# An early-fusion transformer layer with a routed expert stage: loads regrouped at the start, three steps reordered later

## The diff under test

At the start: the class token, the bias and the positions come as one array of 101 rows of 2 x 256, loaded by SP behind patches and text of pair 0; the constants come in two parts, the first with the identity and the rotary tables; ACT issues the projection weights and the other small ones. Patches have two buffers, and pair 1 is embedded right behind pair 0, with its additions and statistics ahead of pair 0's rotary step. The projection weights are split in two halves, the constants are cast in two groups, and the head selector is made by ACT. The first score block stands ahead of the third turn of pair 0.

```diff
-            for dst, src, done in ((C[:, :], consts, const_in), (wq_raw[:, :, :], w_qkv, wq_in), (rw_sb[:, :, :], router_w, rw_in),
-                                   (rb_sb[:, :], router_b.broadcast_to((128, E)), rb_in), (wo_sb[:, :, :], w_o, wo_in),
-                                   (b1_all[:, :, :], b1, b1_in)):
-                sp.dma_start(dst, src).then_inc(done.sem, 16)
+            sp.dma_start(pos_parts[0:PR, :, :], pos).then_inc(pos_in.sem, 16)
+            sp.dma_start(C[:, 0:NFIRST], consts[:, 0:NFIRST]).then_inc(first_consts_in.sem, 16)
             load_patches(1)
+            sp.dma_start(C[:, NFIRST:], consts[:, NFIRST:]).then_inc(const_in.sem, 16)
             load_text(1)
...
-            for u in range(2):
-                act.dma_start(cls_b_sb[TAILS * u:TAILS * u + 1, :], cls_b[0:1, :]).then_inc(cls_in.sem, 16)
-                act.dma_start(cls_b_sb[TAILS * u + 1:TAILS * u + EMB, :], cls_b[1:2, :].broadcast_to((EMB - 1, D))
-                              ).then_inc(cls_in.sem, 16)
-            for u in range(2):
-                act.dma_start(pos_sb[TAILS * u:TAILS * u + EMB, :], pos).then_inc(pos_in.sem, 16)
+            for dst, src, done in ((wq_raw[:, :, :], w_qkv, wq_in), (rw_sb[:, :, :], router_w, rw_in),
+                                   (rb_sb[:, :], router_b.broadcast_to((128, E)), rb_in), (wo_sb[:, :, :], w_o, wo_in),
+                                   (b1_all[:, :, :], b1, b1_in)):
+                act.dma_start(dst, src).then_inc(done.sem, 16)
...
-            dve.wait_ge(pos_in.sem, pos_in.at(0, 2))
-            dve.wait_ge(cls_in.sem, cls_in.at(0, 4))
-            for u in range(2):
-                rows = slice(TAILS * u, TAILS * u + EMB)
-                dve.tensor_tensor(pos_sb[rows, :], pos_sb[rows, :], cls_b_sb[rows, :], ALU.add).then_inc(pos_ready.sem, 1)
+            dve.wait_ge(pos_in.sem, pos_in.at(0, 1))
+            dve.tensor_tensor(pos_sb[0:PR, :], pos_parts[0:PR, 0, :], pos_parts[0:PR, 1, :], ALU.add).then_inc(pos_ready.sem, 1)
...
+            low_weights(0)
             normed(0, h[0], xn, mv, rstd, xn_done, rsqrt1)
+            low_weights(1)
             low_xT(0)
+            embedding(1)
+            first_moments(1)
+            cast_constants(((ident, "ident"), (identb, "ident"), (ident_x, "ident_x"), (mask_main, "mask_main"),
+                            (mask_main_x, "mask_main_x"), (mask_tail, "mask_tail")))
+            for t in range(3):
+                rotary(0, t)
...
-            for t in range(3):
-                rotary(0, t)
-            embedding(1)
-            first_moments(1)
             project_out(-1)
...
             embed(0, True)
+            embed(1)
+            pe.wait_ge(first_consts_in.sem, first_consts_in.at(0, 1))
+            turn_xn(0)
+            pe.wait_ge(w_ready.sem, w_ready.at(0, 2))
+            for t in range(3):
+                project(0, t)
```

```diff
                 if i == PAIRS - 1:
-                    gather_early()
+                    clear_early()
                 second_norm(i)
+            gather_early()
             low_x2(PAIRS - 1)
...
             route_logits(PAIRS - 1)
+            route_counts(PAIRS - 1)
             pick_early()
-            route_counts(PAIRS - 1)
             pick_last()
```

```diff
-            with pool.Fori(0, last) as g:
-                gather_x(g + 2, of_tile(g + 2))
-                gather_h(g + 1, of_tile(g + 1))
+            def store(g):
                 pool.wait_ge(out_done.sem, out_done.before(g))
...
+            with pool.Fori(0, last - 1) as g:
+                gather_x(g + 2, of_tile(g + 2))
+                gather_h(g + 1, of_tile(g + 1))
+                store(g)
+            store(last - 1)
```

More of the change, by code:

```diff
@@ L59 @@
 _at = 0
-for _name, _n in (("ident", 128), ("ident_x", 128), ("mask_main", MAIN), ("mask_main_x", MAIN), ("mask_t_main_x", MAIN), ("mask_tail", S), ("mask_t_main", S), ("mask_t_tail", TAIL), ("cos", 4 * 8), ("sin", 4 * 8),
+for _name, _n in (("ident", 128), ("cos", 4 * 8), ("sin", 4 * 8), ("ident_x", 128), ("mask_main", MAIN), ("mask_main_x", MAIN),
+                  ("mask_t_main_x", MAIN), ("mask_tail", S), ("mask_t_main", S), ("mask_t_tail", TAIL),
                   ("before", 128), ("head_rows", H), ("expert_m8", E), ("valid", 3), ("pad_place", 3),
@@ L65 @@
 NCONST = _at
+NFIRST = COLS["sin"][1]
 def constants():
@@ L122, in before, with build @@
         return self.at(rnd, 0)
-def build(nc, patches, txt, w_emb, cls_b, pos, w_qkv, w_o, router_w, router_b, w1, b1, w2, b2, consts, slots, out):
+def build(nc, patches, txt, w_emb, pos, w_qkv, w_o, router_w, router_b, w1, b1, w2, b2, consts, slots, out):
     rows_x = nc.dram_tensor("rows_x", (NTOK + 1, 2 * D), F16).ap()
@@ L173, in build @@
         head_sel = sb("head_sel", [128, H, 128], F16)
-        cls_b_sb = sb("cls_b_sb", [128, D])
-        pos_sb = sb("pos_sb", [128, D])
+        pos_parts = sb("pos_parts", [128, 2, D])
+        pos_sb = pos_parts[:, 0, :]
         wq_h = sb("wq_h", [128, 2, 3 * D], F16)
@@ L263, in build @@
         wq_raw = spare[:, 0:6 * D].rearrange("p (k n) -> p k n", k=2)
+        patch_of = [patch_sb[:, :, :], spare[:, 2 * H * S:2 * H * S + KP * PR].rearrange("p (k n) -> p k n", k=KP)]
         P32 = spare[:, 0:2 * H * S].rearrange("p (u h q) -> p u h q", u=2, h=H)
@@ L286, in build @@
         passed = sig("passed", 1)
+        first_consts_in = sig("first_consts_in", 1, 16)
         const_in = sig("const_in", 1, 16)
         emb_w_in = [sig(f"emb_w_in{n}", 1, 16) for n in range(3)]
-        cls_in = sig("cls_in", 4, 16)
-        pos_in = sig("pos_in", 2, 16)
+        pos_in = sig("pos_in", 1, 16)
         wq_in = sig("wq_in", 1, 16)
@@ L295, in build @@
         b1_in = sig("b1_in", 1, 16)
[L296 to L299, removed]
+        const_ready = sig("const_ready", 13)
+        heads_ready = sig("heads_ready", 1)
+        split_h = sig("split_h", 2)
+        w_ready = sig("w_ready", 2)
+        pos_ready = sig("pos_ready", 1)
         filled = sig("filled", 9)
         filled_too = sig("filled_too", 6)
-        patches_in = sig("patches_in", 1, 16)
+        patches_in = [sig(f"patches_in{n}", 1, 16) for n in range(2)]
         txt_in = [sig(f"txt_in{p}", 4, 16) for p in range(PAIRS)]
@@ L387, in build @@
         every = {
-            "sync": [passed, const_in, wq_in, wo_in, rw_in, rb_in, b1_in, patches_in, *txt_in, h_out, rows_out, *w1_in, *w2_in, *b2_in, first_in, second_in, idx_in, slots_in, early_in],
+            "sync": [passed, first_consts_in, const_in, pos_in, *patches_in, *txt_in, h_out, rows_out, *w1_in, *w2_in, *b2_in, first_in, second_in, idx_in, slots_in, early_in],
             "gpsimd": [cleared, idx_x_ready, idx_h_ready, idx_out_ready, filled_too, rsqrt1, rsqrt2, pack_lo, xn_done, xn2_done, x2_lo],
-            "scalar": [*emb_w_in, cls_in, pos_in, xT_hi, kT_tail, v_ready, pack_hi, qT_ready, mT_ready, exp_done, ot_odd, oT_ready, x2_hi,
-                       x2T_ready, ew_hi, gT_ready, sig_done, split_h],
+            "scalar": [*emb_w_in, wq_in, wo_in, rw_in, rb_in, b1_in, xT_hi, kT_tail, v_ready, pack_hi, qT_ready, mT_ready, exp_done, ot_odd, oT_ready, x2_hi,
+                       x2T_ready, ew_hi, gT_ready, sig_done, split_h, heads_ready],
             "vector": [const_ready, w_ready, pos_ready, xT_lo, emb_added, ln1, rope, qk_ready, kT_ready, max_done,
@@ L423, in emb_bank @@
         def emb_bank(p):
-            return (PV if p else X)[0:PR, 0, 0:D]
+            return (X, SC[1], PV, PV)[p][0:PR, 0, 0:D]
         def token_rows(dram, img, lo, n):
@@ L456, in load_patches @@
             def load_patches(i):
-                sp.wait_ge(emb_ready.sem, emb_ready.before(i))
-                sp.dma_start(patch_sb[:, :, :], patches[bass.ds(i, 1)].rearrange("a p k n -> p (a k) n")
-                             ).then_inc(patches_in.sem, 16)
+                if i > 1:
+                    sp.wait_ge(emb_ready.sem, emb_ready.at(i - 2, 1))
+                sp.dma_start(patch_of[i % 2], patches[bass.ds(i, 1)].rearrange("a p k n -> p (a k) n")
+                             ).then_inc(patches_in[i % 2].sem, 16)
             def load_text(i):
@@ L597, in low_pack, with clear_early @@
                                        ).then_inc(pack_lo.sem, 1)
+            def clear_early():
+                pool.wait_ge(emb_ready.sem, emb_ready.at(PAIRS - 1, 1))
+                pool.memset(Xg[:, :, :], 0.0).then_inc(cleared.sem, 1)
             def gather_early():
-                pool.wait_ge(emb_ready.sem, emb_ready.at(PAIRS - 1, 1))
                 pool.wait_ge(early_in.sem, early_in.at(0, 1))
@@ L603, in gather_early @@
                 pool.wait_ge(rows_out.sem, rows_out.at(PAIRS - 2, 4))
-                pool.memset(Xg[:, :, :], 0.0).then_inc(cleared.sem, 1)
                 pool.wait_ge(cleared.sem, cleared.at(0, 1))
@@ L700, in _ @@
                     ).then_inc(out_done.sem, 16)
-            pool.wait_ge(x_in.sem, x_in.at(last + 1, 2))
```

(90 more changed lines are left out.)

## The computation

```python
emb = concat([cls, patches @ w.T + b]) + pos          # 37 rows of 256
h   = concat([emb, txt])                              # 165 rows
h   = h + attention(layernorm(h))                     # 16 heads of 16, rotary, causal, W_qkv, W_o
x2  = layernorm(h)
e   = argmax(softmax(x2 @ router_w + router_b))       # one of 8 experts per row
a, g = split(x2 @ w1[e] + b1[e])                      # 2 x 1024
h   = h + (a * sigmoid(g)) @ w2[e] + b2[e]
```

## The kernel as it stood

| | |
|---|---|
| time, median of 3 runs | 354.16 us (351.77 to 355.36) |
| the profiled execution, its own time | 355.26 us |
| its span in the profile | 353.0 us |
| mean granted PE clock | 0.892 |
| PE busy | 280.4 us, 79% |
| DVE busy | 201.7 us, 57% |
| POOL busy | 158.0 us, 45% |
| ACT busy | 143.1 us, 41% |
| chain that ended last | PE 59%, DVE 12%, DMA 11%, issue 7%, POOL 4% |
| in that chain, pos_sb<-in_pos (DMA) | 4% |
| in that chain, id_list<-ids,place (DMA) | 3% |

### Profiler output for the unedited kernel

The page is one execution under the profiler, slowest core; times in us unless marked ns, Lnnn a source line. Parts: engine busy times, 40 slices in busy tenths (PEclk is TensorE's granted clock), DMA queues, the critical chain, the costliest instruction groups (busy, mean ns, idle before and its releaser), DMA issues.

```text
span 353.0 us, 9030 instructions
## 1 busy us (share of the span) xinstructions
PE 280.4 (79%) x3260; PEld 226.8 (64%) x3261; DVE 201.7 (57%) x444; ACT 143.1 (41%) x250; POOL 158.0 (45%) x182
## 2 busy tenths in 40 slices
PE   2207877998899969995883679979999999999930
PEld 1104645695578746773662569878998989898920
DVE  5174877478767895688333447174846556483300
ACT  1011634473367327741730317073545446372200
POOL 6025540171335553425234235554564656474352
PEclk9755998999899989996888559999999999999985
DMA  6757110101010000100176701188879777741110
GB/s 179 246 166 253 55 42 2 37 4 35 7 36 8 17 23 18 26 17 24 32 247 180 262 13 16 48 251 256 278 223 293 200 248 238 226 143 47 42 45 23
DMA packets 30606, 39.78 MB, mean 113 GB/s; under 512 B 6687, under 2 KB 19781, under 8 KB 30570
## 3 DMA queue, kind: packets, MB, share of 16 engines
q10 hardware_dynamic: 13598, 18.36, 17.2%
q1 hardware_dynamic: 13708, 15.55, 14.3%
q0 software_dynamic: 3264, 5.39, 5.3%
HBM read 35.24 MB, written 4.46 MB: 112 GB/s over the span
## 4 chain that ended last, share of the span: by engine, by line
PE 59%; DVE 12%; DMA 11%; issue 7%; POOL 4%; ACT 2%; ACTq 1%; POOLq 1%; DVEq 0%; SPq 0%
PE SC L1301 16%; PE PV L1724 6%; PE X L1724 6%; DVE smax L1029 6%; DMA pos_sb<-in_pos 4%; DMA id_list<-ids,place 3%; PE SC L1381 3%; PE PV L1301 2%; PE SC L1536 2%; DMA xn<-rows_h,idx_h 2%; PE PV L1316 2%; PE X L1301 2%; PE X L1321 2%; PE X L1631 2%; PE SC L1548 2%
## 5 line engine op out<-in xcount | busy, mean ns | idle before, releaser
L1301 PE MATMUL SC<-w_emb_hl,w_hi 128*128 128x208 f16 x512 | 71.4, 257 | 4.0 <-issue 2.2
L1301 PE MATMUL SC<-w_emb_hl,w_lo 128*128 128x208 f16 x256 | 65.7, 257 | 0.0
L1301 PEld LDWEIGHTS SC<-w_emb_hl,w_hi 128*128 128x128 f16 x512 | 48.7, 100 | 6.3 <-issue 2.6
L866 ACT ACTIVATE w_emb_hl<-SC,b_gate 128x208 f32<-128x208 f32 x64 | 27.6, 432 | 55.2 <-PE SC L1301 53.4
L596 POOL TENSOR_TENSOR pack<-qk,pack 128x256 f16<-128x256 f32 x24 | 15.6, 672 | 56.2 <-ACT pack L742 56.2
L1266 DVE SCALAR_TENSOR_TENSOR w_lo<-w_raw,w_hi 128x1024 f16<-128x1024 f32 x28 | 34.4, 1227 | 9.4 <-ACT w_hi L887 9.4
L1724 PE MATMUL PV<-w_raw,u 128*104 128x256 f32 x128 | 38.5, 382 | 0.0
L1239 DVE SCALAR_TENSOR_TENSOR u<-SC,b_lin,w_emb_hl 128x208 f32<-128x208 f32 x64 | 25.8, 429 | 21.7 <-ACT w_emb_hl L866 21.4
L1724 PE MATMUL X<-w_raw,u 128*104 128x256 f32 x128 | 38.1, 379 | 0.0
L1029 DVE TENSOR_REDUCE smax<-SC 128x8 f32<-128x1024 f32 (+2 forms) x28 | 31.6, 1155 | 4.0 <-PE SC L1416 4.0
L697 POOL DMA_INDIRECT out<-O,idx_out x16 | 25.9, 1616 | 11.6 <-issue 11.3
(11 more groups left out here) (213 smaller groups left out, 581.7 us busy)
## 6 DMA issues: line engine op xcount, KB each, us to landing
w_raw<-in_w ACTq DMA_DIRECT2D x64, 256.0 KB, 5.1
w_raw<-in_w SPq DMA_DIRECT2D x32, 256.0 KB, 6.1
patch_sb<-in_patches SPq DMA_DIRECT2D x4, 303.0 KB, 4.0
rows_h<-h SPq DMA_DIRECT2D x8, 128.0 KB
rows_x<-x_hl SPq DMA_DIRECT2D x8, 128.0 KB
w_emb_hl<-in_w_emb ACTq DMA_DIRECT2D x3, 256.0 KB, 5.1
w_raw<-in_w_qkv SPq DMA_DIRECT2D x1, 768.0 KB, 13.2
h<-in_txt SPq DMA_DIRECT2D x8, 91.0 KB
```

The lines of the kernel that those rows point to most:

```text
L866: act.activation(sigm[:, k % 2, :], up_banks[k % 4][:, TT:2 * TT], ACT.Sigmoid, scale=1 / WS, bias=b1_gate[u][:, k:k + 1]).then_inc(sig_do ...
L1301: ins = pe.matmul(dst, a, b, start=(n == 0), stop=(n == len(terms) - 1))
```

## Forecast, written ahead of the run

The first stage was taken to wait on the position load, through one DMA engine at about 25 GB/s. Sum: 354.2 + 0 (start) - 2.9 (routing) - 4.1 (end) = 347 us, 8 times in 10 between 340 and 351.

## On the chip

Change in run time: -1.4%.

The kernel after takes 350.75 us in the median of 15 runs (346.69 to 352.44), the kernel before 355.18 us (351.77 to 357.43). The ratio is 0.986, with a 95% interval from 0.9827 to 0.9893: about 4.4 us or 1.4% less time.

A forecast was written before the change was run, and what follows sets the result against it.

The forecast's parts named there:

- start even: First stage: positions about 3 us later, set against savings of 0.4 and about 2.5 us; even, within 3 us.
- routing 2.9 less: Last pair's deviation put ahead of the early gather, so the whole routing chain gains 2.9 us.
- end 4.1 less: Last result's first store, without unneeded gathers ahead of it, starts at about 340.1 in place of 344.21, 4.1 us earlier.
- the two gains: The routing chain 2.9 us earlier and the last result's first store 4.1 us earlier.
- a gain of 2.5 at the first key copy: Pair 1's embedding and statistics no longer stand before the first key copy at 43.22 us, worth about 2.5 us.
- 0.4 for one addition fewer: At the regrouped start, one addition fewer saves 0.4 us against the later positions.
- The strongest way to slower: Position load shares its engine with everything queued, lands near 31 us, 10 later; eats both gains, about 357 us.
- The other side case: The 101 position rows spread over all engines: positions land at about 12 us, time about 338 us.

The follow-up runs named there:

- the last store alone: Kernel before, with only the last store taken out of the loop, away from gathers nobody needs: 348.78 us, ratio 0.986.
- the deviation and counts alone: Kernel before, with only the last deviation ahead of the early gather and the counts ahead of the early pick: 349.52 us, ratio 0.9884.
- the regrouped start alone: Kernel after, with the last store back in the loop and deviation and counts in their old places: 360.03 us, ratio 1.0168.

## Review

### Why the prediction was near, and where it missed

The prediction was 347 us, 7 less than 354.2, as a sum of three terms: start even, routing 2.9 less, end 4.1 less. The measured gain is 4.4 us. The direction and the two gains held; the term of the start was mis-sized, and it is what keeps the gain small. That the 350.75 us still lie inside the stated range, close to its upper end of 351, is in part luck: the start missed by 6.3 us, the two gains came out 2.1 us larger than forecast, and the whole did 1.6 us better than its three parts in sum.

**Main cause.** With the last store alone the kernel took 4.9 us less than before, with the deviation and counts alone 4.2 us less, and with the regrouped start alone 6.3 us more. The change is two gains of about 9 us in sum, two thirds of which the start takes back. The three together make 2.8 us less, and the whole change measured 4.4; the intervals of the parts (about 2 us each way) cover the difference.

**The start's cause was named rightly, but only one of its two ways to pair 0.** The prediction said that a load of 101 rows would go through one DMA engine, as the 37-row pieces had seemed to, and that the positions would land about 3 us later. They were used 3.3 us later. Padded to 128 rows, with a quarter more bytes, the load was used at 16.98 us in place of 23.87, and the kernel took 341.77 us, 3.5% under the kernel before in place of 1.4%. So one dimension of one array cost some 7.6 us, more than the whole change gained. The Trainium skill, DMA: Bandwidth & Descriptors ("Why a DMA increments its semaphore by 16 and not by 1"), states that the sequencer takes the largest number of engines up to 16 that divides the slowest dimension of both sides, which here is the rows. The traces agree: 16 to 30 GB/s where 101 or 37 rows are left alone, and up to 427 while 128-row loads run.

The second way is SP's queue, which the prediction put at nothing. SP's next issue behind the 101 rows took 7.38 us (0.83 behind 128 rows), so pair 1's patches were issued at 14.36 us and landed at 24.84 (7.81 and 17.98 with 128 rows). PE now embeds pair 1 ahead of pair 0's first turn. That embedding began at 24.98 us, when the patches had landed, and the turn started behind it at 30.19, 1.58 us after DVE began to put out the turn's rows; in the kernel before it started at 27.09, 0.55 us after DVE began. So about 1.0 of the 3.1 us that the turn is late are of this second way (an estimate from these four times), and the chain that ended last goes through the patches and not through the positions. Both ways hang on the same load, and padding mends both; what each is worth alone was not tried.

**The size failed in the step from the positions to the scores.** The prediction set against the 3 us a gain of 2.5 at the first key copy and 0.4 for one addition fewer, and called the start even, within 3 us; it measured 6.3 us more (4.1 to 7.8). At the first key copy even was right: 43.82 us for 43.22. Three things behind it were not in the sum.
- The second score block, which needs the bank that pair 0's third turn writes, came 4.3 us late (50.80 for 46.54). The change put that turn behind the first score block, a move that the prediction did not speak of. With the third turn put back ahead of it, the second block started 3.3 us earlier; 1.4 of that were there at the first key copy already, and some 1.9 are left for the order. In whole time this could not be told from noise.
- The PE clock fell. From 47 to 51 us the granted clock was 0.50, the lower of its two levels, where it had been 1.00 in the kernel before, and the third turn took 1.89 us in place of 1.05. With pair 1's embedding moved ahead, PE was busy 1.26 us from 40 to 43 us, in place of 2.62, just before it fell. With the old order of the third turn the clock fell too (0.50 from 43 to 47 us), so the fall does not come from that order. That the gaps on PE bring it on was not tried.
- The delay then ran into the ids of pair 2, on which the early index and, in SP's queue, an expert's weights wait. With the start alone the ids landed at 193.1 us in place of 186.4, and as the early gather still stood ahead of the last pair's deviation, this was 6.7 us late. Of the ids' delay 4.8 us came with their scatter (184.45 for 179.67 us) and 1.9 with a longer flight (8.67 us for 6.77). With the last store alone, so with the old start, the flight took 8.90 us as well, so what sets it stays open.

That is how 3.3 us at the positions became 6.3 us of time, as far as the traces show it; how the 6.3 divide among the three was not measured.

**The routing term, 2.9 us, held on either start.** Alone it measured 4.2 us (2.4 to 5.8). The index copy of the first indexed gather came 4.5 us earlier with it on the old start (209.85 for 214.38) and, from the start alone to the whole change, 4.3 us earlier on the new one (216.43 for 220.69), by one trace of each. By the ratios to the kernel before (1.0168 and 0.986), the whole change lies some 10.9 us under the start alone, no less than the 9.1 of the two gains alone. So the step of the prediction stands; but the new start had put that copy 6.3 us late, so that in the whole change it is still 2.1 us later than in the kernel before. What ended last there had changed: the deviation came only 0.6 us after the statistics in place of 3.4, as forecast, and the gather then waited for the store of the last x rows, which stood in SP's queue behind weight loads that were 6.4 us late, and landed at 215.24 us.

**The end term, 4.1 us, was right.** Alone it measured 4.9 us (2.9 to 6.9); from the last result to the end of the span it was 4.7 us less. In the whole change the last store starts 0.9 us after the last result in place of 5.3.

**The strongest way to slower** (positions at 31 us, 357 us) did not come, as they landed at 23.9. The other side case, that the 101 rows were spread and the time 338 us, did not hold for 101 rows; it came near to what 128 rows gave, 341.77 us.

### What to carry to other kernels

Before loads are merged, look at the row count of what results: 101 rows of 2 KB landed 3.3 us later than two loads of 37 rows of 1 KB each had, and 128 rows with zeros in them were used 6.9 us earlier than the 101. Look also at what stands behind such a load in its queue: here the patches of the next pair were issued 6.6 us later behind 101 rows than behind 128. A regrouping that brings a gain at one point (pair 1 embedded early) is to be priced with everything that it moves, down to the order of two blocks that share a bank and to the gaps it leaves on PE. And a gain and a loss in one chain are to be measured apart: the reordered steps were worth 4.5 us at the first indexed gather with the old start and 4.3 with the new one, and yet that gather's index copy came 2.1 us later than before, for the start had cost 6.3 there.

### What the runs showed of the hardware

A load on one engine also held the queue that issued it: SP's next issue, of a 128-row load, took 7.38 us behind 101 rows and 0.83 us behind 128 rows in the same place. From 11 us to nearly 15 only 21 to 30 GB/s moved. In the kernel before, the four 37-row pieces of the texts of pairs 2 and 3, 148 KB, took about 6 us at 16 to 25 GB/s, one such rate together and not four, so they seem to share one engine.

The PE clock rose at different points of like executions: during the embedding of pair 1, after 14 us without a matmul, the mean from 24 to 30 us was 0.50 in the whole change and 0.70 in the same kernel with only a later turn put back in its old place. The embedding took 5.41 us in the one and 4.19 in the other, and the turn behind it started 1.2 us apart (30.19 and 28.98 us).
